# One choice-and-placing program for the third mixture, and one program for a norm and the norm of its result

**Profiler page.** The page is one execution under the profiler, slowest core; times in us unless marked ns, Lnnn a source line. Parts: engine busy times, 40 slices in busy tenths (PEclk is TensorE's granted clock), DMA queues, the critical chain, the costliest instruction groups (busy, mean ns, idle before and its releaser), DMA issues. The chain is left out here.

```text
span 2269.6 us, 36516 instructions
## 1 busy us (share of the span) xinstructions
PE 1670.2 (74%) x11025; PEld 1179.1 (52%) x11025; DVE 919.2 (40%) x2442; ACT 717.1 (32%) x1792; POOL 595.1 (26%) x717
## 2 busy tenths in 40 slices
PE   3699997185798638997349457877887668977693
PEld 2355554032365338997226344776873224646682
DVE  1156663656254431221857564322551312642000
ACT  0345553023554303443021201222223234640151
POOL 0000000001010171222810077732734710211324
PEclk8789997596855758999559658998998878555596
DMA  1390000240000217775100013999992100000382
GB/s 39 98 276 1 2 1 10 81 134 1 5 2 1 63 29 202 228 227 149 43 11 1 8 43 91 345 322 287 342 323 66 45 11 1 2 1 9 107 263 73
DMA packets 252807, 223.73 MB, mean 99 GB/s; under 512 B 26179, under 2 KB 230693, under 8 KB 252568
## 3 DMA queue, kind: packets, MB, share of 16 engines
q1 hardware_dynamic: 184242, 149.49, 22.1%
q0 software_dynamic: 19712, 40.01, 5.6%
q10 hardware_dynamic: 48704, 32.38, 4.6%
HBM read 165.26 MB, written 57.44 MB: 98 GB/s over the span
## 5 line engine op out<-in xcount | busy, mean ns | idle before, releaser
L3112 PE MATMUL moe2x_bank<-moe2x_xT,moe2x_w 128*128 128x128 f32 x1056 | 140.2, 289 | 45.3 <-issue 42.9
L2978 POOL DMA_INDIRECT slots_in<-moe2x_xtok,moe2x_slot x144 | 150.1, 1042 | 84.0 <-issue 84.0
L3112 PEld LDWEIGHTS moe2x_bank<-moe2x_xT,moe2x_w 128*128 128x128 f32 x1056 | 129.5, 200 | 54.5 <-issue 40.2
L1820 PE MATMUL expert_y_ps<-expert_w,expert_hid 128*90 128x128 f32 x1024 | 123.5, 274 | 0.0
L1852 ACT ACTIVATE expert_hid<-expert_hid_ps,moe_b1T 128x180 f32<-128x180 f32 x256 | 84.2, 411 | 121.7 <-PE expert_hid_ps L1808 121.7
L1820 PEld LDWEIGHTS expert_y_ps<-expert_w,expert_hid 128*90 128x90 f32 x1024 | 114.4, 160 | 0.1
L3335 DVE COPY moe2x_xT<-moe2x_bank 128x512 f32<-128x512 f32 x66 | 45.6, 691 | 159.9 <-PE moe2x_bank L3100 159.7
L567 POOL TENSOR_TENSOR h<-h,lstm_h1T 128x64 f32<-128x64 f32 x45 | 20.9, 465 | 338.3 <-DVE lstm_h1T L543 338.3
L282 ACT ACT_TABLE_LOAD x12 | 15.4, 1283 | 287.6 <-PEq L80 287.6
L2988 POOL DMA_INDIRECT moe_got<-slots_out,moe_slot_back x72 | 77.6, 1078 | 91.0 <-DMA slots_out<-moe2x_y 69.3
L2836 POOL DMA_INDIRECT moe_got<-slots_out,moe_slot_back x72 | 77.5, 1077 | 83.2 <-SPq L60 61.6
(11 more groups left out here) (568 smaller groups left out, 3851.7 us busy)
## 6 DMA issues: line engine op xcount, KB each, us to landing
moe2x_w<-in_L_ffn_W SPq DMA_DIRECT2D x198, 192.0 KB
expert_w<-in_L_ffn_w SPq DMA_DIRECT2D x128, 256.0 KB
slots_in<-zeros SPq DMA_DIRECT2D x1, 16896.0 KB, 61.8
moe2x_rows<-slots_in SPq DMA_DIRECT2D x66, 256.0 KB, 5.4
slots_out<-moe2x_y ACTq DMA_DIRECT2D x66, 256.0 KB, 5.2
moe2x_w<-in_L_ffn_W ACTq DMA_DIRECT2D x66, 192.0 KB, 5.2
sink_gates<-gate_rows SPq DMA_DIRECT2D x6, 1920.0 KB, 8.2
experts_w<-in_L_ffn_W SPq DMA_DIRECT2D x16, 514.0 KB
```

Of the source, the lines that this page charges most:

```text
L1820: mm = pe.matmul(out, hid[p][:, f, s * HC:(s + 1) * HC], w2[g][:, f, :], start=(f == 0), stop=(f == HID - 1))
L2978: pool.indirect_dma_start(out=slots_in, out_offset=bass.IndirectOffsetOnAxis(ap=slot[:, j, t:t + 1], axis=0), in_=xtok[:, j, :], in_offset ...
L3112: mm = pe.matmul(up_ps[p][f][:, b * P:(b + 1) * P], w[r][:, b, f * P:(f + 1) * P], xT[p][:, b * P:(b + 1) * P], start=True, stop=True)
```

**Timings so far.**

| what | us |
|---|---|
| time, median of 3 runs | 2268.26 (2264.14 to 2271.60) |
| time of the profiled execution | 2271.12 |
| its span in the trace | 2269.6 |
| PE busy | 1670.2 (74%) |
| VectorE (DVE) busy | 919.2 (40%) |
| ScalarE (ACT) busy | 717.1 (32%) |
| GpSimd (POOL) busy | 595.1 (26%) |

**Reference program.**

```python
def _layernorm(x, axis=-1, eps=1e-05):
    m = jnp.mean(x, axis=axis, keepdims=True)
    v = jnp.var(x, axis=axis, keepdims=True)
    return (x - m) / jnp.sqrt(v + eps)

# L1_ffn: layernorm here is the same with gain g and shift b
x1 = layernorm(x, ln1_g, ln1_b)
q = (x1 @ wq).reshape(B, S, NH, dh)
...
# L3_ffn
router_logits = xf @ Wr + br
topk_logits, topk_idx = jax.lax.top_k(router_logits, TOP_K)   # TOP_K = 1, E = 8
topk_gates = jax.nn.softmax(topk_logits, axis=1)
for e in range(E):
    h = jax.nn.relu(xf @ W1[e] + b1[e])
    oe = h @ W2[e] + b2[e]
    mask = (idx_k == e)[:, None]
    out = out + jnp.where(mask, gate_k * oe, 0.0)

# the tower
h = h + _L1_ffn_ref(_layernorm(h, axis=-1), ...)
...
h = h + _L3_ffn_ref(_layernorm(h, axis=-1), ...)
```

**Modification.**

`layernorm_twice` takes the place of `ln4` and `ln4a`. It centres and squares `k.h` once, and from the one variance v makes both inverse roots: that of v + eps for `k.n`, and that of v (1 + eps) + eps^2, which joins the two norms, for `k.r` with gain and shift. `place_single` takes the place of `choose_experts` and `dispatch` for the third mixture: it makes the logits of all tokens first, chooses for all 24 tiles at once, sums the one-hot rows over tiles in five doubling steps on VectorE, takes the place of every token from three wide matmuls and hands all slots to GpSimd together, which then issues the 24 scatters. The loops are written out, the turned tokens are copied by ScalarE.

```diff
+def layernorm_twice(nc, k, name, src, dst, again, gamma, beta, ahead=()):
+    AHEAD = 2
+    with Core(nc, name) as c:
+        gb, eps2 = c.sb("gb", [P, 2]), c.sb("eps2", [P, 1])
+        sq, log, inv, log2, inv2, part = ([c.sb(f"{n}{p}", [P, LC]) for p in range(2)] for n in ("sq", "log", "inv", "log2", "inv2", "part"))
+        xc = c.ps("xc", [P, NLC, BANK])
+        var = [c.ps(f"var{p}", [P, BANK]) for p in range(2)]
+        centred, squared, var_done, logged, logged2 = (c.sem(n) for n in ("centred", "squared", "var_done", "logged", "logged2"))
+        rooted, rooted2, scaled, scaled2, normed = (c.sem(n) for n in ("rooted", "rooted2", "scaled", "scaled2", "normed"))
+        affine_in, ahead_in, eps_ready = c.sem("affine_in"), c.sem("ahead_in"), c.sem("eps_ready")
+        block = c.block()
+        @block.sync
+        def _(sp):
+            sp.dma_start(gb[:, 0:1], gamma.rearrange("(d o) -> d o", o=1)).then_inc(affine_in, 16)
+            sp.dma_start(gb[:, 1:2], beta.rearrange("(d o) -> d o", o=1)).then_inc(affine_in, 16)
+            for weights, source in ahead:
+                sp.dma_start(weights, source, allow_slow_non_contiguous=True).then_inc(ahead_in, 16)
+            sp.wait_ge(ahead_in, 16 * len(ahead) + 1)
+        @block.tensor
+        def _(pe):
+            def centre(i):
+                pe.matmul(xc[:, i, 0:LC], k.centre[:], src[:, ts(i, LC)], start=True, stop=True).then_inc(centred, 1)
+            for i in range(AHEAD):
+                centre(i)
+            for i in range(NLC):
+                if i + AHEAD < NLC:
+                    centre(i + AHEAD)
+                pe.wait_ge(squared, i + 2)
+                if i >= 2:
+                    pe.wait_ge(logged2, i)
+                pe.matmul(var[i % 2][:, 0:LC], k.mean_w[:], sq[i % 2][:], start=True, stop=True).then_inc(var_done, 1)
+        @block.vector
+        def _(dve):
+            dve.memset(eps2[:], EPS * EPS).then_inc(eps_ready, 1)
+            dve.wait_ge(affine_in, 33)
+            for i in range(NLC):
+                p = i % 2
+                dve.wait_ge(rooted, i + 2)
+                dve.tensor_tensor(dst[:, ts(i, LC)], xc[:, i, 0:LC], inv[p][:], ALU.mult).then_inc(scaled, 1)
+                dve.wait_ge(rooted2, i + 2)
+                if i >= 2:
+                    dve.wait_ge(normed, i)
+                dve.scalar_tensor_tensor(out=part[p][:], in0=xc[:, i, 0:LC], scalar=gb[:, 0:1], in1=inv2[p][:],
+                                         op0=ALU.mult, op1=ALU.mult).then_inc(scaled2, 1)
+        @block.scalar
+        def _(act):
+            act.preload_act_table_set("natural_log_exp_and_others")
+            act.wait_ge(affine_in, 33)
+            act.wait_ge(eps_ready, 2)
+            def square(i):
+                act.wait_ge(centred, i + 2)
+                if i >= 2:
+                    act.wait_ge(var_done, i)
+                act.activation(sq[i % 2][:], xc[:, i, 0:LC], ACT.Square).then_inc(squared, 1)
+            def shift(i):
+                act.wait_ge(scaled2, i + 2)
+                act.activation(again[:, ts(i, LC)], part[i % 2][:], ACT.Identity, bias=gb[:, 1:2]).then_inc(normed, 1)
+            square(0)
+            square(1)
+            for i in range(NLC):
+                p = i % 2
+                act.wait_ge(var_done, i + 2)
+                act.activation(log[p][:], var[p][:, 0:LC], ACT.Ln, bias=k.eps[:, 0:1]).then_inc(logged, 1)
+                act.activation(log2[p][:], var[p][:, 0:LC], ACT.Ln, bias=eps2[:, 0:1], scale=1.0 + EPS).then_inc(logged2, 1)
+                act.wait_ge(logged, i + 2)
+                if i >= 2:
+                    act.wait_ge(scaled, i)
+                act.activation(inv[p][:], log[p][:], ACT.Exp, scale=-0.5).then_inc(rooted, 1)
+                act.wait_ge(logged2, i + 2)
+                if i >= 2:
+                    act.wait_ge(scaled2, i)
+                act.activation(inv2[p][:], log2[p][:], ACT.Exp, scale=-0.5).then_inc(rooted2, 1)
+                if i + 2 < NLC:
+                    square(i + 2)
+                if i >= 1:
+                    shift(i - 1)
+            shift(NLC - 1)
...
-        behind(lambda w: layernorm(nc, k, "ln4a", k.n, k.r, ln1_g, ln1_b, ahead=w + out_weights),
+        behind(lambda w: layernorm_twice(nc, k, "ln4", k.h, k.n, k.r, ln1_g, ln1_b, ahead=w + out_weights),
...
+def place_single(nc, k, name, Wr, br, s, slots_in):
+    E = s.E
     spans = -(-s.blocks // TT)
+    STEPS = [1 << n for n in range(NTT.bit_length()) if 1 << n < NTT]
     with Core(nc, name) as c:
...
+        run = [c.sb(f"run{p}", [TT, NTT, E]) for p in range(2)]
+        at, slot_f = c.sb("at", [TT, NTT, E]), c.sb("slot_f", [TT, NTT])
+        x_ps = [c.ps(f"x_ps{p}", [TT, QT, P]) for p in range(2)]
+        cum_ps, small_ps = c.ps("cum_ps", [TT, BANK]), c.ps("small_ps", [TT, BANK])
+        summed = run[len(STEPS) % 2]
...
         @block.gpsimd
         def _(pool):
...
             pool.tensor_copy(fill[:], fill_i[:])
             pool.tensor_copy(number[:], number_i[:])
             pool.drain().then_inc(const_ready, 1)
+            pool.wait_ge(slots_ready, 2)
+            for j in range(NTT):
+                if j % QT == 0:
+                    pool.wait_ge(x_ready, j // QT + 2)
+                pool.indirect_dma_start(out=slots_in, out_offset=bass.IndirectOffsetOnAxis(ap=s.slot[:, j, 0:1], axis=0),
+                                        in_=s.xtok[:, j, :], in_offset=None, bounds_check=s.blocks * P - 1,
+                                        oob_is_err=False).then_inc(stored, 16)
+            pool.wait_ge(stored, 16 * NTT)
         @block.tensor
         def _(pe):
             pe.wait_ge(const_ready, 2)
+            def logits(i):
+                if i >= 2:
+                    pe.wait_ge(lt_ready, i)
+                pe.matmul(lt_ps[i % 2][:, 0:LC], wr[:], k.n[:, ts(i, LC)], start=True, stop=True).then_inc(lt_done, 1)
+            def turn(i):
+                if i >= 2:
+                    pe.wait_ge(x_ready, i)
+                for q in range(QT):
+                    mm = pe.transpose(x_ps[i % 2][:, q, :], k.n[:, i * LC + q * TT:i * LC + (q + 1) * TT], k.ident[:])
+                mm.then_inc(x_turned, 1)
+            logits(0)
+            for i in range(NLC):
+                if i + 1 < NLC:
+                    logits(i + 1)
                 pe.wait_ge(lt_ready, i + 2)
                 for q in range(QT):
+                    mm = pe.transpose(lg_ps[:, QT * i + q, :], lt[i % 2][:, q * TT:(q + 1) * TT], k.ident[0:E, 0:E])
+            mm.then_inc(lg_done, 1)
+            for i in range(2):
+                turn(i)
+            pe.wait_ge(counted, 2)
+            pe.matmul(small_ps[:, 0:E], k.ones[0:TT, 0:TT], summed[:, NTT - 1, :], start=True, stop=True).then_inc(totalled, 1)
             pe.wait_ge(taken_ready, 2)
+            pe.transpose(small_ps[0:E, 0:TT], taken[:], k.ident[0:TT, 0:TT]).then_inc(taken_turned, 1)
+            cols = cum_ps[:, 0:NTT * E]
+            pe.matmul(cols, s.lower[:], s.both[:].rearrange("p j e -> p (j e)"), start=True, stop=False, skip_group_check=True)
+            pe.matmul(cum_ps[:, E:NTT * E], k.ones[0:TT, 0:TT], summed[:, 0:NTT - 1, :].rearrange("p j e -> p (j e)"), start=False,
+                      stop=False, skip_group_check=True)
             pe.wait_ge(takenT_ready, 2)
+            pe.matmul(small_ps[:, 0:E], takenT[:], s.lower[0:E, 0:E], start=True, stop=True).then_inc(first_done, 1)
+            pe.wait_ge(first_ready, 2)
+            pe.matmul(cols.rearrange("p (j e) -> p j e", e=E), k.ident[0:TT, 0:TT],
+                      s.first[:].unsqueeze(1).to_broadcast([TT, NTT, E]), start=False, stop=True, skip_group_check=True).then_inc(cum_done, 1)
+            for i in range(2, NLC):
+                turn(i)
             pe.wait_ge(owner_ready, 2)
             for w in range(spans):
+                mm = pe.matmul(small_ps[0:1, w * TT:(w + 1) * TT], owner[:, w:w + 1], k.ident[0:TT, 0:TT], start=True, stop=True)
             mm.then_inc(owner_turned, 1)
         @block.scalar
         def _(act):
+            for i in range(NLC):
                 act.wait_ge(lt_done, i + 2)
+                act.activation(lt[i % 2][:], lt_ps[i % 2][:, 0:LC], ACT.Identity, bias=bias[:, 0:1]).then_inc(lt_ready, 1)
+            act.wait_ge(lg_done, 2)
+            act.copy(lg[:], lg_ps[:]).then_inc(lg_ready, 1)
+            for i in range(NLC):
+                act.wait_ge(x_turned, i + 2)
+                act.copy(s.xtok[:, ts(i, QT), :], x_ps[i % 2][:]).then_inc(x_ready, 1)
         @block.vector
         def _(dve):
             dve.wait_ge(const_ready, 2)
+            dve.wait_ge(lg_ready, 2)
+            for j in range(NTT):
+                dve.max(best[:, j, :], lg[:, j, :])
+            dve.drain()
+            for j in range(NTT):
+                dve.max_index(besti[:, j, :], best[:, j, :], lg[:, j, :])
+            dve.drain()
+            dve.tensor_copy(bestf[:], besti[:, :, 0])
```

(171 more changed lines are left out.)

7 lines of the change are left out of this document (removed).

**Estimate beforehand.** The prediction took ScalarE to pace the two norms and the third mixture to run chunk by chunk, engine after engine. It summed 2268.3 - 11 - 38 = 2219 us, range 2208 to 2234.

**Effect.** Change in run time: -2.3%.

The change takes the time from 2266.26 us to 2213.57 us (medians, ranges 2264.14 to 2271.60 and 2210.42 to 2220.47; before has one more run here than in the table above). The ratio is 0.9768, with a 95% interval of 0.9737 to 0.9800. The profiled execution took 2210.42 us, its span is 2208.9 us. The profiled pair is further apart (60.7 us in the span) than the medians (52.7 us), since before's is near the slow end of its range and after's was the fastest of its runs.

What follows compares the result with a forecast made beforehand.

Steps and rivals of the forecast that it cites:

- 11 us for the merged norm: Norms around the first attention: dropping one program saves 18.0 us, added Ln and Exp cost nearer 7, net 11 us.
- 38 for the third mixture: Third mixture's choice and placing: the last scatter ends near 2091.5 us in place of 2129.6, 38 us earlier.
- 31 us from first to last scatter: Third mixture: all 24 scatters stand behind the slots with nothing to hide them, 24 x 1.30 = 31 us.
- Its way to end slower: Unbroken scatters back up in their queue at 3.7 us each, 57 us more, time about 2276; chance of slower 0.02.
- two estimates of 14 us: Third mixture before scattering: 14 us for six logit products with turns, then about 14 of VectorE for choice, sums, slots.
- an extra of up to 5 us: Third mixture's logits: if denser products raise TensorE's clock, up to 5 us more comes off, outside the sum.

**Why the prediction was right.**

**Size and direction.** The prediction was 2219 us, 49 us less than the 2268.3 it counted from, with a range of 2208 to 2234; 2213.57 us was measured, 52.7 us less than the 2266.26 it was compared with. Its sum had two terms, 11 us for the merged norm and 38 for the third mixture. In the traces the norm's own stretch is 10 to 11 us shorter and the stretch from the last norm to the mixture's experts 40.9, so both hold there. In timed runs the merged norm alone gave 17 us and the placing program alone 38, so the norm's term was 6 us too small by that measure, and the traces do not pin those 6 us down (see what stays open).

**Main cause.** The largest part of the gain is that TensorE no longer makes the tokens' places by many small products, one after the other on the chain that ends in the scatters: when the three wide products alone were made tile by tile again (71 products, 142 records), with everything else left as after the change, the first scatter came 26.3 us later and the one run took 2238.25 us instead of 2213.57, 25 of the 38 us that the placing program is worth. The prediction did not name these products. It described the old chain as running chunk by chunk, engine after engine, and reckoned the new one from its pieces. Before, VectorE stood still for TensorE 6.2 us of the 8.7 us that each of six chunks took to place (2087.91 - 2079.21), and the count ahead of that took it 10 us more. VectorE's timeline before the change, at the first two chunks:

```profile
2079.21 0.39 DVE L2481 TENSOR_TENSOR dispatch_oh<-dispatch_cum_ps,dispatch_oh 120x8 f32<-120x8 f32 x4 [6.21 <-PE dispatch_tot_ps L2440]
...
2087.91 0.38 DVE L2481 TENSOR_TENSOR dispatch_oh<-dispatch_cum_ps,dispatch_oh 120x8 f32<-120x8 f32 x4 [6.21 <-PE dispatch_tot_ps L2440]
```

These are the products of the placing program before, by line in that stretch (busy, mean ns):

```profile
L2436 PE MATMUL dispatch_cum_ps<-moe_both,ones 120*120 x72 | 17.1, 348 | 0.0
...
L2438 PE MATMUL dispatch_cum_ps<-moe_first,ident 120*120 120x8 f32 x48 | 13.2, 348 | 0.0
...
L2434 PE MATMUL dispatch_cum_ps<-moe_both,moe_lower 120*120 x48 | 12.4, 332 | 0.0
L2440 PE MATMUL dispatch_tot_ps<-moe_both,ones 120*120 x48 | 10.5, 348 | 0.0
```

Its 216 records of 8 columns, and 48 more for the count, follow each other at 0.20 us, each with a load of a 120 x 120 weight: 264 x 0.20 = 53 us on one engine. Three wide products and one for the count replace them. Hardware loops are not the cause: with the loops written out and nothing else changed a chunk still takes 8.76 us. With the small products put back, the stretch up to the experts is still 14 us shorter than before (106.14 against 120.35); what differs there is one product for the count in place of 24, one row of hand-overs in place of six, and the scatters behind the placing and not beside it, and no run takes these apart.

**The bill of the third mixture.** Three hand-overs of VectorE part the chain: the one-hot rows of all tokens, the count and the slots. Its timeline before the change shows them so; after the change the same three start at 2028.29, 2032.09 and 2037.56 us:

```profile
2054.17 0.19 DVE L2357 TENSOR_REDUCE moe_both<-route_oh 120x32 f32 x1 [0.17 <-issue]
2064.46 0.17 DVE L2361 COPY route_count<-route_tot_ps 120x8 f32<-120x8 f32 x1 [10.10 <-PE route_tot_ps L2291]
...
2123.62 0.17 DVE L2487 CAST moe_slot<-dispatch_slot 120x4 f32 x1 [0.15 <-issue]
```

Counted from the first logit product (2032.44 us before, 2013.22 after), in us:

| stretch, up to | before | after | difference |
|---|---|---|---|
| one-hot rows of all tokens ready | 21.9 | 15.4 | -6.5 |
| copy of the count starts | 10.1 | 3.4 | -6.7 |
| last slot written | 59.3 | 5.7 | -53.7 |
| last scatter issued | 5.8 | 31.9 | +26.2 |
| all | 97.1 | 56.4 | -40.7 |

The gain in the placing is more than the gain in time, since the 24 scatters, of which 20 ran beside the placing before, now all stand behind it: 26 us of it are given back. The prediction had this term right, at 31 us from first to last scatter, since it priced a scatter by its own pitch of 0.99 + 0.30 us. Its way to end slower was that the unbroken scatters back up in their queue, at 3.7 us each. That did not come about: the pitch stayed 1.30 us to the last, and GpSimd's first transfer for the experts follows the last scatter as soon as before (GpSimd's timeline, before first, then after):

```profile
2136.53 0.61 POOL L2536 DMA_DIRECT2D experts_w<-in_L_ffn_W  x1 [6.98 <-issue]
```

```profile
2076.65 0.61 POOL L2526 DMA_DIRECT2D experts_w<-in_L_ffn_W  x1 [6.97 <-issue]
```

**What was a little off.** The scatters were forecast 28 us after the first logit product, from two estimates of 14 us, and start 25.5 after it. The two estimates missed in opposite directions, so part of the agreement is luck. VectorE could begin 9.6 us after the first product (2022.79 - 2013.22), not 14, and from there to the first scatter it took 15.9 us (to 2038.68), not 14: in that part the prediction put TensorE's products at nothing, and VectorE waits for them 0.73 + 0.48 + 1.48 + 1.12 = 3.8 us. For the logits the prediction had named an extra of up to 5 us, if dense products raise the clock. The granted clock went to 1.00 for four of the six products, and a product took 0.97 us there against 1.76 in the choice program before. From the start of a product to the next work on TensorE it was 0.90 us at 1.00 against 1.50 for each of the first two, so an estimate of 4 x 0.60 = 2.4 of the 4.4 us is the clock; the rest is not taken apart. The Trainium skill, "TensorE: Matmul & The Clock Gate", section "What's actually happening", says that "the default state is throttled, and activity releases the throttle". The logit products agree with it (0.56 at first, then 1.00). With the wide products made tile by tile it was not released: PE was busy 17.20 of 17.20 us there, at 0.50.

**The norms.** One program of 18.0 us went, one Ln and one Exp a chunk came, and the stretch from the norm ahead to the projections fell by 11.1 us in the profile of the whole change and by 10.2 with the merged norm alone. That is the term as forecast (18.0 less 7), with the 7 made up a little otherwise. A chunk's pace on ScalarE rose from 2.22 to 3.11 us, 5.3 us over six chunks: the added Ln and Exp cost 0.55 and 0.49 us, from one start to the next, and 0.14 us came back, since the first Exp starts 0.54 us behind the activation ahead of it where it had started 0.68 us behind its own Ln. And 1.4 us more went by ahead of the merged program's table load, 3.27 us in place of 1.90. The old pace is 598.91 - 596.69, the starts of two Ln of the second norm before; the later one is

```profile
598.91 0.65 ACT L301 ACTIVATE ln4a_log<-ln4a_var,eps 128x480 f32<-128x480 f32 x1
```

What was not forecast is 1 us more: from the first copy of the projections to the next norm it takes 139.4 to 139.9 us in the three profiles with the merged norm (it alone, the whole change, and that with small products put back) and 140.4 to 140.7 in the three without (before, the loops written out, the placing program alone). The clock goes with it, as the projections' first windows show (before first, then after; length, then PE, PEld, DVE, ACT and POOL busy, PEclk, DMA share, GB/s):

```profile
606.50:611.50 5.00, 4.97 (x7) 2.23 (x8) 1.34 (x2) 0.56 (x1) 0.00 (x0) 0.50 0.00 0
```

```profile
599.00:604.00 5.00, 4.41 (x7) 2.08 (x8) 0.97 (x2) 0.72 (x2) 0.00 (x0) 0.63 0.00 0
```

The granted clock rises earlier in them, at 0.63 over these 5 us against 0.50, though the second window begins 0.6 us ahead of its first product. Over the 5 us from the first product it is 0.60 to 0.71 in the three profiles with the merged norm and 0.50 to 0.51 in the three without.

**What stays open.** In timed comparison the merged norm alone gave 17 us (11 to 21), more than the 11 to 12 that the traces put to it and to the attention behind it. It is not a single odd comparison: with the placing program in both kernels, the merged norm takes the median from 2230.90 to 2213.57 us, again 17 us (from two comparisons whose runs of the kernel before differ by 3 us). The other stretch that differs between these groups of profiles is the second mixture, which no edit touches: 445.6 to 450.0 us in the three profiles with the merged norm, 448.8 to 454.7 in the three without. That is 3.7 us less on average, but the ranges overlap, and two kernels with the same code up to there, the kernel before and the one with the loops written out, differ by 6 us. Whether the merged norm shortens the second mixture is not shown, and the cause of the last 5 to 6 us stays open.

**What to carry to other kernels.**

Count small products by their number, not by their columns: at the half clock one of 8 columns with its weight loads took 0.40 us and one of 192 columns 0.64, so sums over all tiles on VectorE (five doubling steps in 2.3 us) and one wide product in place of 24 small ones took tens of microseconds off this serial chain. When a loop that hides transfers is collapsed, price those transfers at their own pitch and put them behind the new chain: here they took back 26 of 67 us. Merging two programs over the same data gives the length of one program, less what the merged one adds on the engine that sets its pace.

**What the runs showed of the hardware.**

TensorE stayed at its level of 1.2 GHz (granted clock 0.50) through two stretches of 17.2 and 9.8 us, 1 us apart, in which it was busy throughout and did nothing but 8-column products, each record with a load of a 120 x 120 weight; behind two of the 480-column logit products it was granted 1.00. Such a small product was two records of 0.20 us. The section "LDWEIGHTS (loading the stationary operand)" of "TensorE: Matmul & The Clock Gate" in the Trainium skill puts a weight load at its columns divided by 1.2, in ns, which for 120 columns is an estimate of 100 ns. The records here, each a 32-bit weight load with its 8-column product, came at 200 ns, twice that; no run here times the load by itself, and for such a record the measurement decides. Scatters of 120 rows of 512 bytes, issued without a pause by GpSimd, kept 1.30 us each over all 24, with no sign of a queue that fills.
